# Moving one convolution tap of every fourth feed-forward unit from VectorE to ScalarE and GpSimd

### Which function is being tuned?

```python
def act_quant(x):
    scale = 127.0 / jnp.clip(jnp.max(jnp.abs(x), axis=-1, keepdims=True), 1e-05)
    return jnp.clip(jnp.round(x * scale), -128, 127) / scale
...
h = bit_linear(x, w1)                      # 256 -> 1024, quantised
h = depthwise_conv1d(h.transpose(0, 2, 1), conv_w, conv_b)   # three taps along the tokens
h = h.transpose(0, 2, 1)
h = jax.nn.silu(h)
return bit_linear(h, w2)                   # 1024 -> 256, quantised
```

### What does the change do?

For units 2, 6, 10 and 14 VectorE no longer adds the left tap. ScalarE, right after its centre tap, multiplies the same PSUM columns by the left tap's weight into a new SBUF tile `side` (two buffers of 1024 float32 columns); VectorE adds the right tap as before, once ScalarE has read the PSUM area; then GpSimd adds `side` to the unit, and SiLU of that unit waits for GpSimd. TensorE waits for the new ScalarE read as well. `n.negated` and `n.bias_ready` are semaphores of the norm that this stage does not use otherwise.

```diff
@@ -1785,11 +1785,17 @@
         abs_done = sem("abs_done")
         top_done = sem("top_done")
         top_T = sem("top_T")
+        side = sb("side", [P, 2, S // 2], F32)
+        side_done, side_added = n.negated, n.bias_ready
         scaled = sem("a_scaled")
         a_rounded, late_rounded, aq_ready = sem("a_rounded"), sem("late_rounded"), sem("aq_ready")
 
         HALF_S = S // 2
         units = [(half, mt) for half in range(2) for mt in range(HT)]
+        beside = [u for u in range(2 * HT) if u % 4 == 2]
+        beside_until = lambda u: sum(v <= u for v in beside)
+        left_until = lambda u: u + 1 - beside_until(u)
+        left_range = lambda half: (max(HALF_S * half, 1), HALF_S * half + HALF_S)
         first_token = (0, HALF_S - 1)
         centre_at = (0, 1)
 
@@ -1812,6 +1818,14 @@
             @block.gpsimd
             def _(pool):
                 nc.gpsimd.memset(top[:, :], 0.0).then_inc(top_zero, 1)
+                pool.wait_ge(top_zero, 1)
+                for i, u in enumerate(beside):
+                    half, mt = units[u]
+                    lo, hi = left_range(half)
+                    pool.wait_ge(side_done, i + 1)
+                    pool.wait_ge(right_done, u + 1)
+                    nc.gpsimd.tensor_tensor(a[:, mt, lo:hi], a[:, mt, lo:hi], side[:, i % 2, 0:hi - lo],
+                                            ALU.add).then_inc(side_added, 1)
                 for b in range(4):
                     norm_rstd(nc, pool, n, b)
 
@@ -1821,6 +1835,8 @@
                     half, mt = units[u]
                     if u >= 2:
                         pe.wait_ge(right_done, u - 1)
+                        if u - 2 in beside:
+                            pe.wait_ge(side_done, beside_until(u - 2))
                     for c0, w in ((0, BANK), (BANK, BANK), (2 * BANK, 1)):
                         at = first_token[half] + c0
                         for k in range(KD):
@@ -1889,11 +1905,19 @@
                     act.wait_ge(h_ready, u + 1)
                     nc.scalar.activation(a[:, mt, here], h_ps(u)[:, at:at + HALF_S], ACT.Identity,
                                          scale=m.taps[:, mt, 1:2], bias=m.conv_b[:, mt:mt + 1]).then_inc(centre_done, 1)
+                    if u in beside:
+                        i, (lo, hi), h0 = beside.index(u), left_range(half), first_token[half]
+                        if i >= 2:
+                            act.wait_ge(side_added, i - 1)
+                        nc.scalar.activation(side[:, i % 2, 0:hi - lo], h_ps(u)[:, lo - 1 - h0:hi - 1 - h0], ACT.Copy,
+                                             scale=m.taps[:, mt, 0:1]).then_inc(side_done, 1)
 
                 def silu(u):
                     half, mt = units[u]
                     here = slice(HALF_S * half, HALF_S * half + HALF_S)
                     act.wait_ge(right_done, u + 1)
+                    if u in beside:
+                        act.wait_ge(side_added, beside_until(u))
                     nc.scalar.activation(a[:, mt, here], a[:, mt, here], ACT.Silu).then_inc(silu_done, 1)
                     act.wait_ge(silu_done, u + 1)
                     if u >= 2:
@@ -1937,11 +1961,15 @@
                     t0, h0 = HALF_S * half, first_token[half]
                     dve.wait_ge(centre_done, u + 1)
                     lo, hi = max(t0, 1), t0 + HALF_S
-                    nc.vector.scalar_tensor_tensor(out=a[:, mt, lo:hi], in0=h_ps(u)[:, lo - 1 - h0:hi - 1 - h0],
-                                                   scalar=m.taps[:, mt, 0:1], in1=a[:, mt, lo:hi],
-                                                   op0=ALU.mult, op1=ALU.add).then_inc(left_done, 1)
+                    if u in beside:
+                        dve.wait_ge(side_done, beside_until(u))
+                    else:
+                        nc.vector.scalar_tensor_tensor(out=a[:, mt, lo:hi], in0=h_ps(u)[:, lo - 1 - h0:hi - 1 - h0],
+                                                       scalar=m.taps[:, mt, 0:1], in1=a[:, mt, lo:hi],
+                                                       op0=ALU.mult, op1=ALU.add).then_inc(left_done, 1)
                     lo, hi = t0, min(t0 + HALF_S, S - 1)
-                    dve.wait_ge(left_done, u + 1)
+                    if u not in beside:
+                        dve.wait_ge(left_done, left_until(u))
                     nc.vector.scalar_tensor_tensor(out=a[:, mt, lo:hi], in0=h_ps(u)[:, lo + 1 - h0:hi + 1 - h0],
                                                    scalar=m.taps[:, mt, 2:3], in1=a[:, mt, lo:hi],
                                                    op0=ALU.mult, op1=ALU.add).then_inc(right_done, 1)
```

### Where does the old version spend its time?

The page is one execution under the profiler, slowest core; times in us unless marked ns, Lnnn a source line. Parts: engine busy times, 40 slices in busy tenths (PEclk is TensorE's granted clock), DMA queues, the critical chain, the costliest instruction groups (busy, mean ns, idle before and its releaser), DMA issues. The chain is left out here.

```text
span 1430.6 us, 24375 instructions
## 1 busy us (share of the span) xinstructions
PE 1179.7 (82%) x9267; PEld 565.7 (40%) x9267; DVE 1003.6 (70%) x2028; ACT 738.9 (52%) x1533; POOL 515.9 (36%) x289
## 2 busy tenths in 40 slices
PE   5768898899999866789899999989998999684444
PEld 3522223343223354344444444444444443462232
DVE  6679988788876275577675766757685762386978
ACT  3136777677777754124444435444444455247762
POOL 8000000000000061035766676666767689310004
PEclk9869999999999996899999999999999999897976
DMA  3710003030000060530403213130404005200001
GB/s 107 162 51 2 1 1 49 2 46 4 1 1 2 2 223 30 161 71 14 116 24 83 45 60 80 60 80 14 126 14 116 24 1 230 60 1 0 0 1 59
DMA packets 34490, 76.06 MB, mean 53 GB/s; under 512 B 5241, under 2 KB 17951, under 8 KB 33990
## 3 DMA queue, kind: packets, MB, share of 16 engines
q1 hardware_dynamic: 34182, 74.23, 18.8%
q0 software_dynamic: 192, 0.27, 0.2%
HBM read 47.10 MB, written 27.37 MB: 52 GB/s over the span
## 5 line engine op out<-in xcount | busy, mean ns | idle before, releaser
L1262 POOL TENSOR_TENSOR total<-total,xprobs 128x1410 f32<-128x1410 f32 (+12 forms) x160 | 399.9, 2500 | 233.9 <-ACT xprobs L1323 229.0
L1323 ACT ACTIVATE xprobs<-psum 128x193 f32<-128x193 f32 (+5 forms) x560 | 224.1, 429 | 326.1 <-PE psum L1497 174.1
L533 DVE TENSOR_REDUCE mx<-psum 128x2 f32<-128x1024 f32 (+3 forms) x320 | 327.9, 1062 | 67.8 <-PE psum L584 36.9
L514 ACT ACTIVATE probs<-psum 128x512 f32<-128x512 f32 (+3 forms) x640 | 295.8, 537 | 146.4 <-PE psum L630 87.1
L1382 DVE CUSTOM_DVE_ANT_0 xjunk<-psum,contraction_rows 128x512 f16<-128x512 f32 (+3 forms) x448 | 239.0, 583 | 70.0 <-PE psum L1447 38.7
L625 PE MATMUL psum<-contraction_rows 64*128 64x512 f16 (+3 forms) x640 | 174.9, 354 | 24.1 <-ACT probs L514 14.0
L1474 PE MATMUL psum<-xprobs,v_st 128*64 128x193 f32 (+5 forms) x1120 | 181.0, 438 | 8.7 <-ACT xprobs L1323 8.2
L1442 PE MATMUL psum<-KHL,QHH 128*128 128x512 f16 (+3 forms) x448 | 146.8, 348 | 30.7 <-DMA middle<-xdense_qk 17.3
L576 PE MATMUL psum<-contraction_rows 64*128 64x512 f16 (+3 forms) x640 | 147.0, 365 | 28.8 <-DVE mx L533 25.8
L1492 PE MATMUL psum<-QHH,KHL 128*128 128x193 f16 (+5 forms) x560 | 164.9, 300 | 3.1 <-ACT xprobs L1323 2.9
L1493 PE MATMUL psum<-contraction_rows,middle 128*128 128x193 f16 (+5 forms) x560 | 163.6, 296 | 0.0
(11 more groups left out here) (200 smaller groups left out, 1580.2 us busy)
## 6 DMA issues: line engine op xcount, KB each, us to landing
xdense_qk<-middle SPq DMA_DIRECT2D x32, 400.2 KB, 4.0
QHH<-xdense_qk SPq DMA_DIRECT2D x16, 400.2 KB, 7.1
KHL<-xdense_qk SPq DMA_DIRECT2D x16, 400.2 KB, 7.1
contraction_rows<-dense_qk SPq DMA_DIRECT2D x48, 128.0 KB
contraction_rows<-att_x SPq DMA_DIRECT2D x5, 800.5 KB, 8.2
contraction_rows<-xdense_qk SPq DMA_DIRECT2D x8, 400.2 KB, 10.1
middle<-xdense_qk SPq DMA_DIRECT2D x8, 400.2 KB, 11.3
att_x<-middle SPq DMA_DIRECT2D x7, 448.0 KB, 3.1
```

The lines of the kernel that those rows point to most:

```text
L514: nc.scalar.activation(probs[:, i % SETS, j, q0:], s_ps(n)[:, q0:], ACT.Exp, scale=1.0 / SELF_ONE).then_inc(exp_done, 1)
L533: nc.vector.tensor_reduce(mx[c][:, j:j + 2, t, i], pair(n)[:, :, 0:keys], AX, ALU.max).then_inc(aux_used, 1)
L1262: nc.gpsimd.tensor_tensor(total[0:rows, c, :, q0:n], total[0:rows, c, :, q0:n], probs[0:rows, i % SETS, :, q0:n], ALU.add).then_inc(sum_do ...
L1323: nc.scalar.activation(probs[0:rows, i % SETS, h, lo:hi], s_ps(n)[0:rows, 0:hi - lo], ACT.Exp, scale=1.0 / XONE).then_inc(exp_done, 1)
```

### What were the times without the change?

| quantity | before |
|---|---|
| median of 3 runs | 1437.96 us (1435.97 to 1440.01) |
| the profiled execution | 1432.44 us, span 1430.6 us |
| busy over the span: PE, DVE, ACT, POOL | 1179.7, 1003.6, 738.9, 515.9 us |
| first matmul of the feed-forward units | 1300.60 us from the span's start |
| first left tap, last maximum before the output matmuls | 1305.53 us, 1381.90 us |
| first output matmul in the chain of work that ended last | 1382.13 us |

### Did it help?

The kernel needs nearly the same time, 0.29% more.

The kernel became slower. Over 20 runs of each, its median is 1439.78 us (1437.33 to 1446.08) against 1436.81 us (1434.46 to 1440.91) of the kernel before. The ratio is 1.0029, with a 95% interval of 1.0017 to 1.004. The forecast was 1435.8 us in a range of 1432.5 to 1439.5.

What follows compares the result with a forecast made beforehand. The prediction took VectorE to bound the 16 feed-forward units. Gains of 0.2 (units 2 and 6), 0.9 (unit 10) and 1.1 us (unit 14) sum to 2.2 us off 1438.0, giving 1435.8 us, range 1432.5 to 1439.5.

Steps and rivals of the forecast that it cites:

- VectorE bounds the units, at 3.64 us each: Feed-forward units: VectorE's left tap, right tap and maximum run back to back, so left taps start 3.64 us apart.
- The addition takes 2.3 us for 1024 columns: GpSimd's added additions: 2.3 us for 1024 columns, estimated from 3173 ns for mostly 1410 columns.
- Units 2 and 6 together give 0.2 us: Units 2 and 6: ScalarE nearly full, next centre taps about 1 us later, VectorE waits; 0.2 us gained for both.
- Unit 10 gives 0.9 us: Unit 10: token scales follow on VectorE, ScalarE catches up meanwhile, and about 0.9 us of gain stays.
- The quantisation passes the gain on: After unit 10: the first half's quantisation passes that unit's gain of about 0.9 us on through both engines.
- Unit 14 gives 1.1 us: Unit 14: VectorE is behind, centre tap long done; 1.1 us more reaches the last right tap, awaited by output matmuls.
- The reversal I named: Moved-tap units: slow GpSimd addition, SiLU over 1 us late, ScalarE never catches up, about 1441 us; slower by over 0.3%: 0.05.
- Its other half: ScalarE after the moved-tap units: it never catches up once SiLU comes over 1 us late; kernel about 1441 us.
- The 3995 ns: GpSimd's addition: its slowest rows' pace beside a busy VectorE, 3995 ns, taken as the basis for the slower outcome.

### Why was the prediction wrong?

The kernel took 1439.78 us in place of the forecast 1435.8, 0.29% slower than before (1.0029, interval 1.0017 to 1.004) and not 0.15% faster. The main cause is GpSimd's addition of the moved tap: SiLU, and with it everything behind it in ScalarE's order, waits for it, and it also holds up VectorE once. The work put on ScalarE is not the cause. With the additions cut to one column each, which leaves out the rest of those taps, and all else of the change kept, the stretch of the 16 units, from their first matmul to the first output matmul, took 79.97 us, against 81.53 us before and 85.44 us with them, and the kernel became faster than before (ratio 0.9981, interval 0.9963 to 0.9998).

The steps in turn:

- *VectorE bounds the units, at 3.64 us each.* Right for before. After, it holds only for the units that no addition comes ahead of. The change made a second loop long: right tap, GpSimd's addition, SiLU, magnitudes, then the centre tap of the unit after next, for which VectorE waits. VectorE's busy time fell by 4.6 us while the stretch grew by 3.9 us.
- *The addition takes 2.3 us for 1024 columns.* That is right where it runs undisturbed (2.34 us in unit 10), and wrong in units 2, 6 and 14, where it took 3.16 to 3.20 us. VectorE's running maximum, a 1.22 us operation with both inputs in SBUF, starts right behind the right tap and about 0.25 us ahead of the addition, and holds it. Even a one-column addition took 1.00 us there, and 0.19 us in unit 10, where no maximum ran. The Trainium skill says this (page "SBUF — State Buffer", section "Who interferes with whom"): a VectorE instruction with two SBUF inputs and a GpSimd instruction that reads SBUF exclude each other, and the one that starts first goes first. By that rule, the trace agrees: the one-column addition that started 0.27 us after the maximum ended at 1323.54 us, just after the maximum's 1323.49.
- *Units 2 and 6 together give 0.2 us.* This is the step that failed most: the stretch lost 3.6 us there. ScalarE stood idle 1.69 us for the addition in unit 2, and VectorE's right tap of unit 5 came 1.8 us later than before, that of unit 9 3.6 us later. With the additions at full size but nobody waiting for them, unit 9 came 0.3 us earlier than before (37.38 against 37.69 us). So 0.2 us was about right for ScalarE's product alone, though with some luck, as it is the sum of two larger terms: with one-column additions unit 3 came 0.5 us later than before (16.30 against 15.81 us), as VectorE waited 1.67 us for the product of unit 2, and unit 6 won 0.8 us back. What was mis-sized is the wait behind GpSimd: I let ScalarE's slack absorb the addition. Against the run with one column, the wait costs 1.3 us up to unit 5 and 1.5 us from unit 5 to unit 9 where TensorE's clock was full there (15.33 against 13.79 us), 2.8 us in all. The remaining 1.1 us up to unit 9 went with TensorE's clock: with extra matmuls that kept it full, unit 9 came at 40.22 us in place of 41.31.
- *Unit 10 gives 0.9 us.* The gain did not appear: unit 9 to unit 10 took 3.56 us against 3.65 before. The forecast left out TensorE, whose matmul group for unit 10 ran at a granted clock of 0.54 and took 3.5 us in place of 2.0. With those extra matmuls the same step took 2.36 us, a gain of 1.3 us. The slow group of unit 10 does not come from the wait behind GpSimd: it took 3.0 to 3.7 us in every profile of the changed kernel and its variants but that one, also with one-column additions and with nobody waiting for the addition (3.7 us in both), and 2.0 us in both profiles of the kernel before.
- *The quantisation passes the gain on.* It did not get there. VectorE's four-element operation of the token scales, which has one SBUF tensor as input, started during the addition of unit 10 and ended with it: 1.88 us in place of 0.17. That cost 1.7 us from unit 10 to unit 11 (7.48 against 5.77 us). With unit 10's addition alone cut to one column, the operation took 0.17 us and the step 5.77 us again. From there to unit 13 nothing more was lost or gained (13.76 us in both).
- *Unit 14 gives 1.1 us.* Right: from the right tap of unit 13 to that of unit 15 the kernel took 17.90 us against 19.22, a gain of 1.3 us, and the addition is not in the way of the output matmuls.

The sum as measured, before against changed: 3.6 us lost up to unit 9, 0.1 won at unit 10, 1.7 lost by the hold, 1.3 won at unit 14, which is the 3.9 us of the stretch. Between the run with one column (79.97 us) and the changed kernel (85.44 us), the 5.5 us are 2.8 us of waiting behind GpSimd, 1.7 us of VectorE held, and about 1.0 us of TensorE's clock, which fell at unit 6 as well.

The reversal I named, a slow addition that brings SiLU over 1 us late, at 1441 us, is the part that happened: the addition took 3.2 us, and ScalarE stood idle for 1.7 us before SiLU of unit 2. Its other half did not: ScalarE caught up by the next unit each time (units 4 and 5 stand 3.65 us apart again), and 2.7 of the 5.5 us came by the hold in unit 10 and by TensorE's clock, which the reversal did not name. I gave slower by over 0.3% only 0.05.

The pace behind that reversal was misread. The 3995 ns were not a slow row but a wider addition, of 1792 columns; 1410 columns took 3173 ns, and both come to between 2.2 and 2.3 ns for a column. The widest addition in the profile of the kernel before, 1100 to 1290 us (busy us, mean ns, idle before):

```profile
L1262 POOL TENSOR_TENSOR total<-total,xprobs 128x1792 f32<-128x1792 f32 x1 | 4.0, 3995 | 0.8 <-ACT xprobs L1323 0.8
```

The warning stood elsewhere in the profile of the kernel before, in the norm, where a four-element operation of GpSimd took 4.16 us beside a VectorE operation with two SBUF inputs, and 0.23 us where no such operation ran. It ended at 1400.59 us, just after VectorE's at 1400.49:

```profile
1396.09 4.40 DVE L1985 TENSOR_TENSOR contraction_rows<-contraction_rows,rep 128x4096 f32<-128x4096 f32 x1
...
1396.43 4.16 POOL L692 TENSOR_SCALAR ln_var<-ln_mv 128x4 f32<-128x4 f32 x1
...
1418.44 0.23 POOL L692 TENSOR_SCALAR ln_var<-ln_mv 128x4 f32<-128x4 f32 x1 [4.82 <-DVE ln_mv L684]
```

What stays open: TensorE's part. That a full clock is worth 2.3 us of the changed kernel's stretch is shown. Why the clock fell is not shown. The group of unit 10 was slow in all profiles with the moved tap, except the one with the larger number of extra matmuls. The group of unit 6 was slow in two of the three profiles with the full additions and at most four extra matmuls for each unit, and not in the third, nor in the two with one-column additions or no wait; so two executions with the same work up to unit 9 differed by 1.1 us. Each of these kernels was profiled once, so how often the clock falls at unit 6 is open. Nor was it tried what the wait would cost with the maximum out of the addition's way. The addition would be 3.16 - 2.34 = 0.8 us shorter, so by estimate about half of ScalarE's idle 1.69 us would go.

### What carries over to other kernels?

Before giving work to an idle engine, follow its result to the first consumer and then on through that consumer's own program order: an in-order engine that waits 1.7 us for one unit delays everything queued behind it, here the centre tap that the bounding engine needs two units later. Put the slow helper's work where a unit's slack is longer than its whole duration (unit 14 here, which won 1.3 us), or off the chain of that unit. Price the helper from a row in which the same neighbour runs, and look at both sides: here VectorE's maximum, with two SBUF inputs, held GpSimd's addition (3.16 us in place of 2.34), and the addition held a small VectorE operation (1.88 us in place of 0.17).
